# The edge stage of a graph-attention and expert kernel as a loop of 16 groups in place of straight code

**Profiler page.** How to read it: one execution, slowest core, us unless ns; L and a number is a source line. 1 busy time by engine, 2 the same in 40 slices (tenths; PEclk the granted TensorE clock), 3 DMA queues, 4 the chain that set the end, 5 groups by cost and what they waited for, 6 DMA issues and landing times. The chain is left out here.

```text
span 1969.3 us, 36012 instructions
## 1 busy us (share of the span) xinstructions
PE 1752.0 (89%) x9495; PEld 1465.2 (74%) x9496; DVE 1464.7 (74%) x2727; ACT 1248.2 (63%) x3160; POOL 1175.5 (60%) x1298
## 2 busy tenths in 40 slices
PE   5899579999999999999999999995887999999950
PEld 3566458878888887788888878873876999999950
DVE  6554569999999999999999999997885343433325
ACT  2244359999999999989999999985611333333310
POOL 2522577777777777777777777751536555555510
PEclk9989689999999999999999999999568999999985
DMA  6656677877877777888777878851911222222229
GB/s 219 151 180 195 203 233 241 242 239 239 240 242 242 242 240 236 244 240 241 239 242 235 242 241 243 243 167 63 334 38 62 70 72 69 69 72 69 71 86 332
DMA packets 217673, 372.61 MB, mean 189 GB/s; under 512 B 45049, under 2 KB 103397, under 8 KB 217333
## 3 DMA queue, kind: packets, MB, share of 16 engines
q1 hardware_dynamic: 157233, 214.44, 33.4%
q0 software_dynamic: 52992, 147.92, 26.5%
q10 hardware_dynamic: 7284, 8.39, 1.2%
HBM read 316.51 MB, written 55.32 MB: 189 GB/s over the span
## 5 line engine op out<-in xcount | busy, mean ns | idle before, releaser
L758 POOL DMA_INDIRECT rows<-left_rows,idx x880 | 836.0, 950 | 276.0 <-issue 264.0
L1096 PE MATMUL p_row<-rights,hotT 128*128 128x256 f32 x1760 | 503.1, 367 | 48.3 <-DMA rows<-left_rows,idx 27.4
L1098 PE MATMUL p_row<-rows,ident 128*128 128x256 f32 x1760 | 530.0, 383 | 0.0
L1159 PE MATMUL p_gain<-W,hots 128*128 128x264 f32 x1760 | 471.7, 391 | 10.3 <-DVE acc L950 8.5
L1096 PEld LDWEIGHTS p_row<-rights,hotT 128*128 128x128 f32 x1760 | 321.8, 192 | 121.6 <-issue 72.9
L1159 PEld LDWEIGHTS p_gain<-W,hots 128*128 128x128 f32 x1760 | 323.2, 190 | 82.5 <-issue 18.8
L985 ACT ACTIVATE L<-p_row 128x512 f32<-128x512 f32 x440 | 259.5, 590 | 123.8 <-PE p_row L1098 122.4
L921 DVE TENSOR_TENSOR W<-rows,p_weights 128x1024 f32<-128x1024 f32 x220 | 267.0, 1214 | 50.5 <-PE p_gain L1159 48.3
L1055 ACT ACTIVATE far<-iota_row,dl 128x128 f32<-128x128 f32 x880 | 299.2, 391 | 0.0
L1585 ACT ACTIVATE e_hT<-e_ph,b_column 128x128 f32<-128x128 f32 x420 | 120.1, 368 | 267.2 <-PE e_ph L1610 267.2
L830 DVE TENSOR_TENSOR L<-L,p_weights 128x1024 f32<-128x1024 f32 x220 | 265.9, 1209 | 17.2 <-ACT L L985 17.2
(11 more groups left out here) (248 smaller groups left out, 1949.0 us busy)
## 6 DMA issues: line engine op xcount, KB each, us to landing
rights<-right_rows SPq DMA_DIRECT2D x440, 256.0 KB
locals<-item_locals SPq DMA_DIRECT2D x110, 256.0 KB
rows<-left_rows,idx POOLq DMA_INDIRECT x880
right_rows<-p_parts SPq DMA_DIRECT2D x49, 256.0 KB, 2.5
c_rows<-results SPq DMA_DIRECT2D x12, 1024.0 KB, 13.4
w<-in_L_ffn_W SPq DMA_DIRECT2D x16, 512.0 KB, 6.4
left_rows<-p_y SPq DMA_DIRECT2D x49, 132.0 KB, 2.2
kept_rows<-X SPq DMA_DIRECT2D x7, 896.0 KB, 4.5
```

The source lines that it names most:

```text
L758: nc.gpsimd.indirect_dma_start(out=rows[:, g.slot(RINGS), n, :], out_offset=None, in_=d["left"][:, :], in_offset=bass.IndirectOffsetOnAxis ...
L1096: nc.tensor.matmul(to, hotT[:, g.slot(2), i, :], rights[:, g.slot(2), n, part * D:(part + 1) * D], start=(part == 0), stop=False)
L1098: last = nc.tensor.matmul(to, s["ident"][:, :], rows[:, g.slot(RINGS), i, 0:D], start=False, stop=True)
L1159: last = nc.tensor.matmul(p_gain[:, n, 0:D + H], hots[:, g.slot(2), i, :], W[:, g.slot(2), i, :, :].rearrange("p h c -> p (h c)"), start=( ...
```

**Timings so far.**

| | us |
|---|---|
| three executions, median (lowest to highest) | 1971.33 (1971.08 to 1971.9) |
| the profiled execution, its own time | 1971.08 |
| its span in the trace | 1969.3 |
| busy PE / PE weight load | 1752.0 / 1465.2 |
| busy DVE / ACT / POOL | 1464.7 / 1248.2 / 1175.5 |

**Task.**

```python
N, E, D, H, C = (6250, 100000, 256, 8, 32)
x_l = (x @ W_l + b_l).reshape(n, H, C)
x_r = (x @ W_r + b_r).reshape(n, H, C)
x_j = x_l[src]
g = leaky_relu(x_r[dst] + x_j, 0.2)
alpha = einsum('ehc,hc->eh', g, att) + log(edge_attr)[:, None]
ex = exp(alpha - segment_max(alpha, dst)[dst])
alpha = ex / (segment_sum(ex, dst)[dst] + 1e-16)
out = segment_sum(x_j * alpha[..., None], dst).reshape(n, H * C) + bias
# x = layernorm(x) goes in, x + out comes out; the experts follow:
# h = gelu(x @ W1[e] + b1[e]); y = h @ W2[e] + b2[e], for the two best e of each row
```

**Patch.** All five engines get `un = 16` groups (2 * TURN) for the edge stage. `pipeline` gets a parameter `unrolled`, the least number of steps that stay out of the loop at the end; POOL, SP and PE pass TURN, so that all engines have the same number of turns: `first = 1`, `turns = (224 - 8) // 16 = 13` (on DVE `(224 - 7) // 16`), which is 12 passes of 16 groups, with 16 groups written out ahead of them and 16 behind. On ACT the largest offset is 1, and `(224 - 1) // 16` is 13 too. The stages themselves are the same.

```diff
@@ -106,7 +106,7 @@
         eng.wait_ge(sem, value)
 
 
-def pipeline(eng, steps, stages, un=UN):
+def pipeline(eng, steps, stages, un=UN, unrolled=0):
 
     most, least = max(a for a, _ in stages), min(a for a, _ in stages)
 
@@ -117,7 +117,7 @@
                 stage(g)
 
     first = max(1, -(least // un))
-    turns = max(first, (steps - max(most, 0)) // un)
+    turns = max(first, (steps - max(most, unrolled)) // un)
     for c in range(-most, first * un):
         at(0, c)
     if turns > first:
@@ -760,7 +760,7 @@
                             in_offset=bass.IndirectOffsetOnAxis(ap=idx[:, parity(g), at:at + 1], axis=0),
                         ).then_inc(gathered[r], 16)
 
-                pipeline(pool, GROUPS, [(0, live(gather))], GROUPS)
+                pipeline(pool, GROUPS, [(0, live(gather))], 2 * TURN, TURN)
 
             @block.sync
             def _(sp):
@@ -799,7 +799,7 @@
                                  .rearrange("(c b) -> b c", b=BLOCKS), allow_slow_non_contiguous=True).then_inc(keys_in, 16)
                 sp.dma_start(first16[:, :], flat_locals[0:(CHUNKS - 1) * CHUNK * P + 1][::CHUNK * P].partition_broadcast(H),
                              allow_slow_non_contiguous=True).then_inc(firsts_in, 16)
-                pipeline(sp, GROUPS, [(1, live(load_rights)), (4, live(load_locals)), (6, load_chunk)], GROUPS)
+                pipeline(sp, GROUPS, [(1, live(load_rights)), (4, live(load_locals)), (6, load_chunk)], 2 * TURN, TURN)
 
             @block.vector
             def _(v):
@@ -950,7 +950,7 @@
                         nc.vector.tensor_tensor(to, to, p_gain[:, n, 0:D + H], ALU.add).then_inc(added, 1)
                     return stage
 
-                list_sources(Step(0, 0, GROUPS))
+                list_sources(Step(0, 0, 2 * TURN))
                 v.wait_ge(keys_spread, 1)
                 nc.vector.tensor_copy(key_of[:, :, :], p_row[:, 0, 0:2 * CHUNKS].rearrange("p (a k) -> p a k", a=2)
                                       ).then_inc(matched, 1)
@@ -971,7 +971,7 @@
                 pipeline(v, GROUPS, [(0, live(scale)), (0, live(put_linear)), (0, set_open), (1 - SUM, live(add(0))), (-1, sweep), (0, live(score)),
                                      (-2, bind), (-1, sweep_back), (-2, carry_over), (TURN - 1, list_ahead), (0, empty),
                                      (-2, raise_first), (-2, raise_last), (-2, shift), (-1, set_ends), (-WEIGH, live(weigh)),
-                                     (1 - SUM, live(add(1)))], GROUPS)
+                                     (1 - SUM, live(add(1)))], 2 * TURN)
 
             @block.scalar
             def _(act):
@@ -1070,7 +1070,7 @@
                 pipeline(act, GROUPS, [(-1, keep_mark(0)), (-1, keep_mark(1)), (-1, keep_mark(2)), (1, live(part)), (0, live(rectify(0))),
                                        (1, live(one_hot)), (late, live(measure(0))), (late, live(measure(1))), (-4, exp_drop), (-3, mark_first),
                                        (0, live(rectify(1))), (-4, exp_weights), (late, live(measure(2))), (late, live(measure(3))), (-4, lower),
-                                       (late, live(mark))], GROUPS)
+                                       (late, live(mark))], 2 * TURN)
 
             @block.tensor
             def _(pe):
@@ -1164,7 +1164,7 @@
 
                 pipeline(pe, GROUPS, [(0, live(sum_rows(0))), (-2, turn), (-5, let_fall), (-SUM, live(gain(0))),
                                       (-3, spread_ends), (-4, turn_back), (0, live(sum_rows(1))), (-SUM, live(gain(1))),
-                                      (0, spread_mark(0)), (0, spread_mark(1)), (0, spread_mark(2))], GROUPS)
+                                      (0, spread_mark(0)), (0, spread_mark(1)), (0, spread_mark(2))], 2 * TURN, TURN)
 
 
 def route(nc, d, s, Wg, bg, W1, b1, W2):
```

**Estimate beforehand.** The prediction took POOL's gathers, one every 1.25 us, to bound the edge stage. It added 12 us for POOL's turns and 12 us for its register work to 1971 us, giving 1995 us, between 1972 and 2045 us.

**After the run.** Change in run time: +1.5%.

| | before | after |
|---|---|---|
| median of 4 executions, us | 1971.62 | 1999.57 |
| lowest to highest, us | 1971.08 to 1972.1 | 1998.08 to 2004.66 |
| ratio, 95% interval | | 1.0146 (1.0128 to 1.0165) |
| span of the profiled execution, us | 1969.3 | 2003.1 |

A forecast was written before the change was run, and what follows sets the result against it.

The forecast's parts named there:

- POOL sets the pace: Edge stage: POOL's gathers, one every 1.25 us, set the pace and leave POOL no spare time to make up stops.
- POOL's turn, 12 x 1 us: Edge stage: POOL stops about 1 us at each of 12 returns to its loop head, adding 12 us.
- a fifth of a gap per group for POOL's register work, 12 us: Edge stage: register wait values in 192 groups cost POOL a fifth of 58 us, taken as 12 us.
- The upper bound of 58 us: Edge stage: most that POOL's register work could add, one more 0.30 us gap in each of 192 groups.
- The turns of ACT and DVE were put at nothing: Edge stage: no time added for these turns; DVE's stops partly coincide with POOL's, register work hides in free 5% and 8%.
- The rival named: Edge stage: looping lessens PE's 72 us of issue, POOL's turn hidden, about 1965 us; chance of faster by over 0.2%: 0.09.

**Why the time came near the forecast though the reason was wrong.**

**The time.** 1995 us was forecast, with 1972 to 2045 as the range, and 1999.57 us measured: 28 us more than before, where 24 were expected. That the sum came near is luck: both of its terms, 12 us for POOL's turns and 12 us for POOL's register work, measured nothing, and the loss came from two other engines.

**The cause of the loss.** ACT and DVE each stop for about 3 us when they return to the head of the 16-group loop. Either stop reaches PE at once, through tiles that are only two to four groups deep (PE waits once in each of the 11 turns, 17.0 us in all, for ACT's one-hot tile, and with ACT straight 20.0 us for DVE's `ends`), and delays the weighing that frees the slots of the gathers. With both engines back in straight code and POOL, SP and PE still looped, the kernel took 1973.89 us, ratio 0.9998 (0.9982 to 1.0014): the whole loss is theirs. They do not add up. With ACT straight and DVE looped it took 2002.15 us, with DVE straight and ACT looped 2006.37 us, against 1999.57 us with both looped. In one turn of the kernel with both looped, DVE's stop begins 2.3 us behind the end of ACT's (886.03 to 888.33 us), and it leaves 2.2 us of idle time on average, where with ACT straight it leaves 3.15 us: part of DVE's turn passes while ACT holds the others up. That the rest adds nothing either is shown by the times alone.

**The step "POOL sets the pace" held for the kernel before only.** From it the prediction concluded that each stop of POOL reaches the end. Before, POOL made 758 gathers in 950 us with a uniform gap of 0.30 us, and PE waited for rows (27.4 us in the whole span). After the change, 28 of 204 groups were gathered exactly 0.74 us behind the weighing that freed their slot, against none before: the 16-group ring had filled, and the pace was set by the engines that use the rows. The period of 16 groups rose from 80.28 to 82.85 us.

**The step "POOL's turn, 12 x 1 us" failed.** Twelve passes have 11 returns, and the gap at the head of POOL's loop is 0.30 us, like any other. With the gathers alone put back into straight code the kernel took 2001.72 us, ratio 1.0158 (1.0127 to 1.0190), no better. The stop of 0.97 us was read from the experts' loop on DVE and carried over to POOL; it belonged to DVE, and in the longer loop it grew there to 3.15 us (measured with ACT straight).

**The step "a fifth of a gap per group for POOL's register work, 12 us" failed.** Its size is nothing. The kernel with POOL, SP and PE looped has register values in the waits of their loops and the time of straight code. The upper bound of 58 us was never approached.

**The turns of ACT and DVE were put at nothing, and that step mattered most.** The prediction let DVE's stop fall into the same time as POOL's, gave ACT's turn no term at all, and took the register work on both as hidden by their free 5% and 8%. A free share spread over 950 us does not absorb a stop of 3 us at one place. Stops put into ACT's straight code at the places of the turns showed where the slack ends: a gap of 1.17 us between ACT's own activations was made up (1971.06 us, ratio 0.9991, interval 0.9976 to 1.0006), a gap of 2.75 us cost 0.2% (0.01 to 0.39), and 3.22 us cost 0.78% (0.53 to 1.04). ACT's loop alone, with gaps of 3.18 us on average, cost 0.97% (0.70 to 1.25). By the time of 16 groups, the 3.22 us cost 1.2 us, so about 2 us of such a stop are made up. The stop itself is thus most of what the loop costs on ACT. The remainder, some 0.5 us in 16 groups, is not settled, and with it whether ACT's register work is hidden.

**What the stop is.** It is most likely a wait for instructions. This is argued from the records: no run changed the fetching by itself. In the kernel after, from 883.1 to 886.03 us, the time of one stop of ACT, the DMA view has one packet of the instruction queue:

```profile
q14 instruction: 1, 0.01, 0.7%
```

That a stop holds a packet says little by itself: with ACT alone looped, windows of the same length 40 us behind each stop hold one as well. Its place says more. In that run a packet starts 1.0 to 1.6 us into each of the 11 stops, and in 10 of them ACT goes on 1.75 to 1.92 us behind the packet's start; the eleventh, the longest (4.43 us), holds two packets. With ACT straight and DVE looped, DVE goes on 1.92 to 2.04 us behind the start of a packet in all 11 turns, also in those whose idle time is put down to a wait for ACT.

The counts of packets go with it. With POOL, SP and PE looped the page has 81 packets on this queue; with ACT and DVE looped too it has 147, that is 66 more in 11 returns. Either of the two engines brings 33 of them, three in each return: with ACT or with DVE straight the count is 114. POOL's loop takes 8 away (155 with POOL straight). The other instruction queue, taken to be PE's, fell from 63 packets to 25 with the loops of POOL, SP and PE in place, so it seems that PE's loop was kept and not fetched anew in each turn. In the trace of the kernel after, one turn has some 430 instructions on ACT, 370 on DVE, 190 on SP, 114 on POOL and 940 on PE, with weight loads and matmuls counted. The Trainium skill, "Runtime: NRT & Kernel Launch", section "Instruction fetch mechanics", says that a taken branch whose target is not in the engine's present window of instructions makes it fetch the page before it can go on, and that the window is larger on PE than on the others. The trace agrees with both: stops of 3 us with a packet in them on ACT and DVE, and none on PE with more than twice as many instructions.

**The rival named, a gain from fewer fetched instructions (1965 us), did not come.** It rested on 41.1 + 13.2 + 17.7 = 72 us that PE was said to lose. The 41.1 and 17.7 us of these are idle time of the weight load, which runs beside the matmuls; PE itself was idle for only 950 - 926.6 = 23 us of the 950. With ACT and DVE straight, the rival's condition was met in part: POOL's turn cost nothing, and between 350 and 1300 us the weight load's issue time ahead of the products `p_row` fell from 40.2 to 14.3 us, while that ahead of `p_gain` rose from 16.5 to 28.0 us. But the gathers set the pace, and the ratio was 0.9998. The looped ACT and DVE fetched more.

**What to carry to other kernels.**

Price a hardware loop by the stop at its turn, engine by engine and for its own body: here nothing on three engines and 3 us on two, whatever their busy share. The length of the body does not tell it across engines, since PE's was the longest and cost nothing; the packets of the instruction queues do, which rose by 33 with the loop of ACT or of DVE and fell with those of POOL and PE. Of a stop, what the tiles between the engines can hold is made up, here about 2 us of ACT's. So loop the engines that keep their body and leave those that fetch it anew and have short rings straight: that form (three engines looped, two straight) had the time of straight code. And when two engines stop in the same part of a turn, undoing one shows nothing; undo both before either is acquitted.

**What the runs showed of the hardware that was not expected.**

- The turn of a loop stopped ACT for 2.96 us on average with all engines looped and for 3.18 us with ACT alone looped (11 turns each), DVE for 3.15 us with ACT straight, and POOL, whose gap stayed 0.30 us, not at all.
- Register values as goals of waits cost nothing that shows: 1973.89 us with them in the loops of POOL, SP and PE, against 1973.38 us. For ACT and DVE it stays open.
- Small activations overlap: 14 copies of 128 x 1 take 1.39 us and 36 take 3.44 us, 0.09 to 0.10 us each, where one by itself has a duration of 0.19 us.
- An idle time called issue can be a wait for a semaphore. POOL had 262.6 us of it, up to 2.1 us at once, with no loop of its own; only the fixed 0.74 us behind another engine's instruction gave it away.
